# Layer norm's normalisation on ScalarE, 16-bit operands in the output projections, and scores ahead of maxima

**Profiler page.** The page is one execution under the profiler, slowest core; times in us unless marked ns, Lnnn a source line. Parts: engine busy times, 40 slices in busy tenths (PEclk is TensorE's granted clock), DMA queues, the critical chain, the costliest instruction groups (busy, mean ns, idle before and its releaser), DMA issues. The chain is left out here.

```text
span 1449.5 us, 38973 instructions
## 1 busy us (share of the span) xinstructions
PE 1318.3 (91%) x16460; PEld 1125.8 (78%) x16460; DVE 1035.4 (71%) x1902; ACT 742.8 (51%) x1356; POOL 812.7 (56%) x832
## 2 busy tenths in 40 slices
PE   4999899886999999999978999999999999999587
PEld 3777777764888888889966888888888888888587
DVE  4577777756778877887647787878787878776485
ACT  2356666552545544554524655555555555554354
POOL 2266777665645544545515656555555556566364
PEclk9588999966999999999977999999999999999799
DMA  5001110002000000000010000000010000000000
GB/s 133 12 11 47 47 33 2 2 2 66 2 2 2 2 2 2 2 2 2 2 40 7 2 7 2 7 2 7 2 46 2 2 2 2 2 2 2 12 15 24
DMA packets 31959, 20.36 MB, mean 14 GB/s; under 512 B 21415, under 2 KB 30315, under 8 KB 31787
## 3 DMA queue, kind: packets, MB, share of 16 engines
q1 hardware_dynamic: 31786, 17.86, 4.9%
HBM read 16.54 MB, written 1.31 MB: 12 GB/s over the span
## 5 line engine op out<-in xcount | busy, mean ns | idle before, releaser
L521 POOL TENSOR_TENSOR cross_probs_l<-cross_probs 128x1024 f16<-128x1024 f32 x160 | 303.3, 1895 | 95.0 <-ACT cross_probs L593 94.0
L593 ACT ACTIVATE cross_probs<-cross_score 128x1024 f32<-128x1024 f32 x160 | 164.1, 1025 | 230.4 <-PE cross_score L837 230.4
L690 DVE TENSOR_REDUCE cross_top<-cross_max 128x2 f32<-128x1024 f32 x160 | 194.5, 1216 | 9.4 <-PE cross_max L811 9.2
L1610 POOL TENSOR_TENSOR ad_probs_l<-ad_probs 128x1024 f16<-128x1024 f32 x64 | 121.0, 1894 | 94.5 <-ACT ad_probs L1687 93.9
L593 ACT ACTIVATE self_probs<-self_score 128x1024 f32<-128x1024 f32 x80 | 82.1, 1026 | 148.6 <-PE self_score L837 148.6
L521 POOL TENSOR_TENSOR self_probs_l<-self_probs 128x1024 f16<-128x1024 f32 x80 | 152.2, 1903 | 2.0 <-ACT self_probs L593 1.6
L857 PEld LDWEIGHTS cross_pv<-cross_v_h,cross_probs 128*128 128x128 bf16 x1280 | 117.2, 98 | 34.0 <-issue 26.3
L857 PE MATMUL cross_pv<-cross_v_h,cross_probs 128*128 128x65 bf16 x1280 | 136.4, 196 | 2.9 <-POOL cross_probs_l L521 2.8
L858 PE MATMUL cross_pv<-cross_v_l,cross_probs 128*128 128x64 f16 x1280 | 134.9, 195 | 0.0
L859 PE MATMUL cross_pv<-cross_v_h,cross_probs_l 128*128 128x65 bf16 x1280 | 134.5, 194 | 0.0
L676 DVE TENSOR_TENSOR cross_qk_l<-cross_shared,cross_qk_h 128x256 fp32r<-128x256 f32 (+1 forms) x160 | 88.0, 556 | 56.0 <-ACT cross_qk_h L578 55.6
(11 more groups left out here) (426 smaller groups left out, 4869.5 us busy)
## 6 DMA issues: line engine op xcount, KB each, us to landing
ad_ctx_rows<-in_ctx SPq DMA_DIRECT2D x8, 192.0 KB, 2.9
cross_ctx_rows<-in_ctx SPq DMA_DIRECT2D x8, 192.0 KB, 2.5
sw_raw<-in_L_xattn_wq SPq DMA_DIRECT2D x2, 640.0 KB, 6.1
sw_raw<-in_L_xattn_wk SPq DMA_DIRECT2D x2, 640.0 KB, 4.4
sw_raw<-in_L_xattn_wv SPq DMA_DIRECT2D x2, 640.0 KB, 3.9
cw_raw<-in_L_xattn_wq SPq DMA_DIRECT2D x2, 640.0 KB, 4.1
lr_raw<-in_L_xattn_w_ff SPq DMA_DIRECT2D x2, 640.0 KB
out<-x_rows SPq DMA_DIRECT2D x8, 160.0 KB, 1.9
```

The lines of the kernel that those rows point to most:

```text
L521: nc.gpsimd.tensor_tensor(probs_l[:, n % PR, :, :].rearrange("p j k -> p (j k)"), whole, whole.bitcast(BF16)[:, 1::2], ALU.subtract).then_ ...
L593: nc.scalar.activation(probs[:, n % PR, :, :].rearrange("p j k -> p (j k)"), score_bank[:, :], ACT.Exp, scale=SCALE).then_inc(exped, 1)
L690: nc.vector.reduce_max(out, scores, AX.X).then_inc(max_read, 1)
L1610: nc.gpsimd.tensor_tensor(probs_l[:, n % PR, :, :].rearrange("p j k -> p (j k)"), whole, whole.bitcast(BF16)[:, 1::2], ALU.subtract).then_ ...
```

**Starting point.**

| what | value |
|---|---|
| time, median of 3 runs | 1448.77 us |
| the profiled execution: its time / its span | 1451.27 / 1449.5 us |
| TensorE matmul busy | 1318.3 us (91%) |
| VectorE busy | 1035.4 us (71%) |
| ScalarE busy | 742.8 us (51%) |
| GpSimd busy | 812.7 us (56%) |
| 430 to 730 us (self): TensorE / VectorE / ScalarE busy | 284.00 / 229.64 / 153.50 us of 300 |
| 1000 to 1300 us (cross): TensorE / VectorE / ScalarE busy | 296.01 / 226.17 / 166.70 us of 300 |
| granted TensorE clock in both stretches | 1.00 |

**Reference program.**

```python
def cross_attention(x, ctx, wq, wk, wv, wo, bo):       # HEADS = 20, DHEAD = 64, inner = 1280
    q, k, v = x @ wq, ctx @ wk, ctx @ wv                # split into 20 heads of 64
    attn = softmax(q @ k.T * SCALE)
    return (attn @ v) @ wo + bo

x = cross_attention(layer_norm(x, g1, be1), layer_norm(x, g1, be1), wq1, wk1, wv1, wo1, bo1) + x   # "self"
x = cross_attention(layer_norm(x, g2, be2), context, wq2, wk2, wv2, wo2, bo2) + x                  # "cross"
return geglu_ff(layer_norm(x, g3, be3), w_ff1, b_ff1, w_ff2, b_ff2) + x                            # "ff"
```

**Change tried.** Four things are done together. (1) The normalised rows are made by ScalarE (scale and offset of each row, with the offset made by GpSimd) and no longer by VectorE. (2) The high part of the transposed layer norm is rounded by ScalarE; VectorE makes the low part of the first 128 features, and the second tile's in one operation over all its rows. (3) The output projection's operands are bf16 high and fp16 low parts in place of fp32r, in three matmuls of 160 columns a chunk in place of one of 320 and one of 160; VectorE adds the result to the rows in one operation in place of two. (4) In each round the scores of a pair are issued ahead of the maxima of the next but one.

```diff
-        attn_th = sb("attn_th", [P, NCH, SEQ], F32R)
-        attn_tl = sb("attn_tl", [P, NCH, SEQ], F32R)
+        attn_th = sb("attn_th", [P, NCH, SEQ], BF16)
+        attn_tl = sb("attn_tl", [P, NCH, SEQ], F16)
...
@@ GpSimd, inverse_root
+                nc.gpsimd.tensor_tensor(neg_mean[:, :], mean_var[:, :, 0], neg[:, :], ALU.mult)
                 nc.gpsimd.tensor_tensor(rstd[:, :], var_eps[:, :], half_neg[:, :], ALU.pow).then_inc(rstd_ready, 1)
+                pool.wait_ge(rstd_ready, b + 1)
+                nc.gpsimd.tensor_tensor(offset[:, :], neg_mean[:, :], rstd[:, :], ALU.mult).then_inc(offset_ready, 1)
...
@@ ScalarE, ln_transposed (slot 4), and normalise (slot 3, at the end of the first round)
+                act.wait_ge(lnt_ready, b + 1)
+                nc.scalar.copy(ln_h[b % 2][:, :, :], ln_t[:, :, :]).then_inc(ln_hi, 1)
+
+            def normalise(b):
+                act.wait_ge(offset_ready, b + 1)
+                for t in range(QT):
+                    row, scaled = x[:, b * QT + t, :], dict(bias=offset[:, t:t + 1], scale=rstd[:, t:t + 1])
+                    nc.scalar.activation(xn[:, t, 0, :], row[:, 0:HA], ACT.Identity, **scaled)
+                    ins = nc.scalar.activation(xn[:, t, 1, :].rearrange("p (r f) -> p r f", r=REP),
+                                               row[:, None, HA:HID].to_broadcast([P, REP, HB]), ACT.Identity, **scaled)
+                ins.then_inc(xn_ready, 1)
...
@@ VectorE, layer norm (its own normalise, four tensor_scalar, is gone)
-                    dve.wait_ge(lnt_ready, b + 1)
-                    nc.vector.tensor_copy(h[:, :, :], ln_t[:, :, :]).then_inc(emptied, 1)
-                    dve.wait_ge(emptied, ring.read(kind, period, key))
-                    nc.vector.tensor_tensor(low[:, :], ln_t[:, 0, :], h[:, 0, :], ALU.subtract)
-                    nc.vector.tensor_tensor(h[HB:2 * HB, 1, :], ln_t[HB:2 * HB, 1, :], h[HB:2 * HB, 1, :], ALU.subtract)
-                    nc.vector.tensor_tensor(h[3 * HB:P, 1, :], ln_t[3 * HB:P, 1, :], h[3 * HB:P, 1, :],
-                                            ALU.subtract).then_inc(ln_ready, 1)
+                    dve.wait_ge(ln_hi, b + 1)
+                    nc.vector.tensor_tensor(low[:, :], ln_t[:, 0, :], h[:, 0, :], ALU.subtract).then_inc(emptied, 1)
+                    nc.vector.scalar_tensor_tensor(h[:, 1, :], h[:, 1, :], low_rows[:, 0:1], ln_t[:, 1, :],
+                                                   ALU.mult, ALU.add).then_inc(ln_ready, 1)
...
@@ VectorE, output rows
-                    nc.vector.tensor_tensor(row, bank_[:, 0:HID], row, ALU.add).then_inc(part_ready, 1)
-                    dve.wait_ge(part_ready, b * QT + i + 1)
-                    nc.vector.tensor_tensor(row, bank_[:, HID:2 * HID], row, ALU.add).then_inc(emptied, 1)
+                    nc.vector.tensor_tensor(row, bank_[:, 0:HID], row, ALU.add).then_inc(emptied, 1)
...
@@ TensorE, output projection
+                    rows, passes = slice(i * P, (i + 1) * P), ((attn_th, wo_h), (attn_th, wo_l), (attn_tl, wo_h))
                     for k in range(NCH):
-                        rows = slice(i * P, (i + 1) * P)
-                        nc.tensor.matmul(bank_[:, 0:2 * HID], attn_th[:, k, rows], wo_hl[:, k, :, :].rearrange("p a n -> p (a n)"),
-                                         start=k == 0, stop=False)
-                        mm = nc.tensor.matmul(bank_[:, 0:HID], attn_tl[:, k, rows], wo_hl[:, k, 0, :], start=False, stop=k == NCH - 1)
+                        for n, (lhs, rhs) in enumerate(passes):
+                            mm = nc.tensor.matmul(bank_[:, 0:HID], lhs[:, k, rows], rhs[:, k, :], start=k == 0 and n == 0,
+                                                  stop=k == NCH - 1 and n == 2)
...
@@ TensorE, slot
                     if (work := before(s, SCORE, cur, prev)) is not None:
                         less_max(r, work)
+                    if (work := before(s, SCORE, cur, prev)) is not None:
+                        score(r, work)
                     if (work := before(s, MAX, cur, prev)) is not None:
                         find_max(kind, s, r, work, period)
-                    if (work := before(s, SCORE, cur, prev)) is not None:
-                        score(r, work)
```

More of the change, by code:

```diff
@@ L147, in __init__ @@
         self.v = [sb(f"wv_{i}", [P, INNER], F32R) for i in "hls"]
-        self.wo_hl = sb("wo_hl", [P, NCH, 2, HID], F32R)
+        self.wo_h, self.wo_l = sb("wo_h", [P, NCH, HID], BF16), sb("wo_l", [P, NCH, HID], F16)
         self.gain = sb("gain", [P, 2], F32)
@@ L183, in operands @@
         if w == "o":
-            return self.raw_o, self.wo_hl[:, :, 0, :], self.wo_hl[:, :, 1, :], slice(0, P)
+            return self.raw_o, self.wo_h[:, :, :], self.wo_l[:, :, :], slice(0, P)
         raw = self.raw[part]
@@ L260, in __init__ @@
         raw = stack.enter_context(nc.sbuf_tensor("lr_raw", [P, 4 * DFF], F32, side="right"))
-        self.wo_hl = stack.enter_context(nc.sbuf_tensor("lr_wo_hl", [P, NCH, 2, HID], F32R, side="right"))
+        self.wo_h = stack.enter_context(nc.sbuf_tensor("lr_wo_h", [P, NCH, HID], BF16, side="right"))
+        self.wo_l = stack.enter_context(nc.sbuf_tensor("lr_wo_l", [P, NCH, HID], F16, side="right"))
         self.gain, self.shift = (stack.enter_context(nc.sbuf_tensor(f"lr_{what}", [P, 2], F32, side="right")) for what in ("gain", "shift"))
@@ L386, in attention @@
         wq, wk, wv = weights.q, weights.k, weights.v
-        wo_hl = background.wo_hl if cross else weights.wo_hl
+        wo_h, wo_l = (background.wo_h, background.wo_l) if cross else (weights.wo_h, weights.wo_l)
         gain, shift, bo_row = weights.gain, weights.shift, weights.bo_row
@@ L392, in attention @@
         half_neg = sb("half_neg", [P, QT], F32)
+        neg = sb("neg", [P, QT], F32)
+        neg_mean = sb("neg_mean", [P, QT], F32)
+        offset = sb("offset", [P, QT], F32)
+        low_rows = sb("low_rows", [P, 1], F32)
         eps = sb("eps", [P, QT], F32)
@@ L443, in attention @@
         rstd_ready = sem("rstd_ready")
+        offset_ready = sem("offset_ready")
         xn_ready = sem("xn_ready")
         lnt_ready = sem("lnt_ready")
+        ln_hi = sem("ln_hi")
         ln_ready = sem("ln_ready")
@@ L460, in attention @@
         x_bo_ready = sem("x_bo_ready")
-        part_ready = sem("part_ready")
         block = stack.enter_context(nc.Block())
@@ L489, in inverse_root @@
                 pool.wait_ge(var_eps_ready, b + 1)
+                nc.gpsimd.tensor_tensor(neg_mean[:, :], mean_var[:, :, 0], neg[:, :], ALU.mult)
                 nc.gpsimd.tensor_tensor(rstd[:, :], var_eps[:, :], half_neg[:, :], ALU.pow).then_inc(rstd_ready, 1)
+                pool.wait_ge(rstd_ready, b + 1)
+                nc.gpsimd.tensor_tensor(offset[:, :], neg_mean[:, :], rstd[:, :], ALU.mult).then_inc(offset_ready, 1)
             def split_wo():
                 pool.wait_ge(background.wo_in, 16)
-                nc.gpsimd.tensor_copy(wo_hl[:, :, 0, :], background.wo).then_inc(wo_hi, 1)
+                nc.gpsimd.tensor_copy(wo_h[:, :, :], background.wo).then_inc(wo_hi, 1)
                 pool.wait_ge(wo_hi, 1)
-                nc.gpsimd.tensor_tensor(wo_hl[:, :, 1, :], background.wo, wo_hl[:, :, 0, :], ALU.subtract).then_inc(wo_split, 1)
+                nc.gpsimd.tensor_tensor(wo_l[:, :, :], background.wo, wo_h[:, :, :], ALU.subtract).then_inc(wo_split, 1)
             def split_maxima(batch, p):
@@ L529, in _ @@
             nc.gpsimd.memset(half_neg[:, :], -0.5)
+            nc.gpsimd.memset(neg[:, :], -1.0)
             nc.gpsimd.memset(eps[:, :], EPS).then_inc(filler, 1)
@@ L603, in slot @@
                             extra(kind, period, key, {"cur": cur, "prev": prev, "nxt": nxt}[key[1]])
+                    if s == 3 and r == 0 and nxt is not None:
+                        normalise(nxt[0])
+            normalise(0)
             for key in ring.keys["first"][:PRE]:
@@ L619, in statistics @@
                 ins.then_inc(var_ready, 1)
[L621 to L630, removed]
             def extra(kind, period, key, batch):
@@ L690, in slot @@
                         nc.vector.reduce_max(out, scores, AX.X).then_inc(max_read, 1)
-                    if s == 3 and r == 0 and nxt is not None:
-                        normalise(nxt[0])
                     for at, key in items(kind, s):
@@ L711, in slot @@
                                             ALU.mult).then_inc(attn_ready, 1)
+            for n in range(REP):
+                nc.vector.memset(low_rows[n * HB:(n + 1) * HB, :], -1.0 * (n % 2))
             statistics(0)
-            normalise(0)
             for key in ring.keys["first"][:PRE]:
```

**Forecast.** TensorE was taken to bound both attention stages. From 1449 us, 14 for the output projection and 16 for waits on VectorE were subtracted and 5 of new waits added: 1424 us, range 1412 to 1440.

**Effect.** New time over old: 0.9636, so faster.

The changed kernel took 1398.93 us, the median of 4 runs (1394.16 to 1400.57), against 1449.34 us for the kernel before, now the median of 4: ratio 0.9636, 95% interval 0.9608 to 0.9664.

The account below looks back on a forecast made before the run.

Parts of the forecast that it names:

- TensorE bounds both stages: Self and cross attention: TensorE busy 284 and 296 of 300 us, so other engines' work counts only where TensorE waits.
- The output projection: Output projection in both stages: three 16-bit matmuls, 0.21 us a chunk, save 0.045 us on each of 320 chunks, 14 us.
- The layer norm's work on VectorE: Slots 3 and 4: about 1.9 us less VectorE work a batch, credited with 10 us in self and 6 in cross.
- The listed waits: TensorE's waits for VectorE, 14.0 us in self and 9.0 in cross, at most 2.1 and 1.9 us, cap the gain.
- ScalarE's added work and later maxima: Slots 3 and 4: ScalarE gains about 1.8 us a batch, maxima come 0.7 us later; 5 us of new waits charged.

**Why the change brought twice what was forecast.**

The forecast was 25 us less, 1424 us, in a range of 1412 to 1440; measured was 50 us less, 1398.93 us. The main cause of the measured outcome is the layer norm's part of the change, 33 us: with it alone the kernel took 1415.42 us against 1448.19. More than half of these 33 us come from a hold. VectorE's normalising and casting had been held behind GpSimd's 1.9 us operation on the probabilities, and both now run on ScalarE, where nothing was seen to hold them. When the old operations were put back on VectorE as spare work nobody reads, 21 us came back (1436.08 us; 17 us by the ratios). With reductions of the same length in their place, none did (1415.16 us). Most of the rest goes with a shorter run of VectorE work behind the cast, and 17 us of the 50 are the output projection's.

**That TensorE bounds both stages, so that only its own work and its waits count: right.** Where TensorE had no wait that the change takes away, the pipeline's slots are as long as before (3.23 us in self's slot 1 both times).

**The output projection, 14 us from 0.26 to 0.21 us for each group of matmuls on one 128-row chunk: right.** Alone it brought the kernel to 1431.53 us, 16.7 us less (ratio 0.9888, 0.9855 to 0.9921), and its slots shrank by 0.46 to 0.53 us, 15.6 us over 8 batches of both stages. That is 0.046 to 0.053 us a chunk. The records show a weight load of 0.19 us for fp32r and 0.10 us for the 16-bit types. The Trainium skill, in "TensorE: Matmul & The Clock Gate", section "Weight-path perf modes — Fast Weight Load (FWL) and DoubleRow", says that a faster weight load is on for 128 weights of a type other than FP32 and was measured at about 2 times. The two lengths agree with that. Whether the longer load is what made the old chunk 0.26 us long was not tried.

**The layer norm's work on VectorE, four operations of 0.34 us, a cast of 0.95 us and a subtraction, 1.9 us a batch, credited with 16 us: this is the step that failed.** The part alone brought 33 us. The lengths were medians over cross, and a median hides an operation that is long once a batch: one of four normalising operations was held to 1.92 us, and the cast in self took 2.12 us against 0.43 us alone. The 0.95 us of the cast in cross were no plain length either, as every steady one of them ended 0.28 us after GpSimd's operation. The list of lengths showed a longest of 1936 ns for the normalising operation, which asked to be explained. (The 1.9 us come out of the listed lengths only if the four operations are counted as 0.26 us from start to start; by their lengths it is 2.1.) So about 3.3 us of standing still a batch left VectorE in self (1.6 + 1.7) and 2.1 us in cross (1.6 + 0.5), besides the work. The hold is shown three ways. Each held operation ends 0.1 to 0.3 us after GpSimd's. The same cast read from PSUM takes 0.69 us beside GpSimd's operation. And reductions in the same place keep their length and, where VectorE has a wait to fill, cost nothing. The Trainium skill has it in "SBUF — State Buffer", section "Who interferes with whom": the port pair that VectorE and GpSimd share is an exclusive lock, taken by copy, cast and tensor_scalar in their 2-port modes, and the loser fully blocks. It says that a reduction never contends on trn2, and that an operation with two SBUF inputs contends with a GpSimd instruction that reads SBUF. This case's traces agree: a cast and a tensor_scalar were held to the end of GpSimd's operation, a subtraction with two SBUF inputs was too (1.39 us for 0.42), and no reduction was (0.28 to 0.42 us beside it).

**The listed waits as the most that could be won: too low.** The forecast credited 10 us of TensorE's 14 us of waits for the weighted output in self and 6 us of its 9 for the maxima in cross. With the layer norm's part alone self shrank by 2.7 us a batch in its steady part, where that wait was 2.1 us. TensorE's wait for a PSUM bank in slot 4 (0.5 us a batch, put down to VectorE's low part, which stood behind the held normalising operation) went too, and was not counted.

**That ScalarE's added work and later maxima cost 5 us: no such cost was found.** ScalarE's normalising operations take 0.49 us each, more than VectorE's 0.34 us unheld, yet no slot grew by more than 0.03 us in the kernel with only the layer norm's part. VectorE did stand idle for ScalarE's rounding, 0.88 us in self where 0.6 was counted, and in the steady batches TensorE did not wait for it. The later maxima shift time between slots (cross slot 2 longer by 0.21 us, slot 5 shorter by 0.23). With the old order put back in the changed kernel it took 1403.24 us, ratio 0.9678 (0.9645 to 0.9712) against 0.9636 (0.9608 to 0.9664).

**Not in the forecast's sum: the shorter run behind the cast.** Of the 33 us of the layer norm's part, 12 to 16 did not come back with the old operations. Some 12 of them are in slot 5, which is 0.71 us shorter in self and 0.85 us in cross than in the kernel before although the holds are there again. Behind the held operation VectorE needed 1.35 us before and needs 0.66 us now until it is free of the layer norm, 0.7 us less in both stages. The forecast had counted one subtraction for this, inside its 1.9 us. The match in size is from the traces; the shorter run was not tried by itself, so that it is the cause is argued.

What stays open: the new order's share, 4 to 6 us as measured and nothing in the steady batches; and how the hold and the shorter run would share the gain without one another, as the 21 us were measured with the shorter run in place.

**What to carry to other kernels.**

Look at the spread of an operation's length, not at its median. One that is long once a batch, and ends just after an operation of GpSimd, is held, and VectorE loses up to the whole of that operation (1.9 us here). The median may be a held length too, as the cast's 0.95 us was; compare it with the shortest. Moving such work to ScalarE, or giving it a form that isn't held, can then be worth several times its plain length, but what stands behind it on the same engine may be held in its place. How much of a hold reaches the bounding engine depends on the slack of the place: 3.3 us of holds a batch cost 1.95 us in self, while a copy held for 1.5 us in cross cost 0.3 us at most. To price a hold, put the old work back twice, in the held form and in another of the same length, and see in the trace that the two engines really meet.

**What the runs showed of the hardware.**

- VectorE's fp32 tensor_scalar and copy or cast from SBUF to SBUF were held behind GpSimd's tensor_tensor to its end: 1.92 us for 0.34, and 2.12 us for 0.43. What is left after the release is 0.1 us for 128 columns and 0.28 us for 512, less than the plain length.
- VectorE's subtraction with two SBUF inputs was held as well, 1.39 us for 0.42, and ended 0.28 us after GpSimd's operation. The cast with a PSUM input (0.69 us) and reductions over SBUF (0.28 to 0.42 us) ran beside the same GpSimd operation and were never longer.
- A normalising operation on VectorE that had begun 0.12 us before GpSimd's operation kept its 0.34 us. ScalarE's cast from SBUF to SBUF kept its 0.62 us inside GpSimd's operation.
- A 160-column matmul with 16-bit weights starts 0.07 us after the one before. With fp32r weights a pair of 320 and 160 columns takes 0.26 us, though its columns alone are 0.20 us at 2.4 GHz.
